# Eight of seventeen tile transposes by DMA, and reciprocal roots issued at the ends of sums

### Which function is being tuned?

```python
# x: (4, 4096, 1024) f32; 8 heads of 128; FFN width 4096
xn = layernorm(x)
v = (xn @ input_weights.T)                        # split into 8 heads
att = einsum('hqk,bhkd->bhqd', probs, v)          # probs: fixed Gaussian band per head,
                                                  # std 1, 2, 4, 8, offset -1, -2, -4, -8
ffn = relu(xn @ w1 + b1) @ w2 + b2
out = x + att @ output_weight.T + ffn
```

### What was edited?

Tiles 9 to 16 are no longer transposed by TensorE and copied by ScalarE. SyncE waits until the last tile load has landed, and for each of these tiles until it is normalised, and issues a transposing DMA from the normalised buffer to `xn`; TensorE's values of the tile wait for that DMA, as does VectorE's next write to the buffer. The bias load and the projection's weight wait for the last of these DMAs. ScalarE's roots stand at other places in its order (up to three tiles ahead); VectorE runs its statistics a tile ahead from tile 5 on; TensorE has five value groups instead of four ahead of tile 4's transposes; the band rows come two tiles later; and the third attention group stands ahead of the first projection.

```diff
+XT = 9
...
+            sync.wait_ge(s_x[NT - 1], 16)
+            for t in range(XT, NT):
+                sync.wait_ge(s_xn, t + 1)
+                sync.dma_start_transpose(
+                    xn.rearrange("p (c n) -> p c n", c=8)[:, :, t * 128:(t + 1) * 128],
+                    xntm[t % 4][:, :]).then_inc(s_xd[t - XT], 16)
+            sync.wait_ge(s_xd[NT - 1 - XT], 16)
             sync.dma_start(b2_sb[:, :], b2t[:, :]).then_inc(s_b2, 16)
...
+            g.wait_ge(s_xd[NT - 1 - XT], 16)
             g.dma_start(wout_sb.rearrange("p (c n) -> p c n", c=8),
...
             def values(i):
-                pe.wait_ge(s_xfm, t + 1)
+                if t < XT:
+                    pe.wait_ge(s_xfm, t + 1)
+                else:
+                    pe.wait_ge(s_xd[t - XT], 16)
...
             def attend(c):
-                    pe.wait_ge(s_xfm, NT)
...
             transposes(3)
-            for i in range(7, 11):
+            for i in range(7, 12):
                 values(i)
             transposes(4)
-            for i in range(11, 16):
+            for i in range(12, 16):
                 values(i)
             for t in range(4, NT):
                 values(2 * t + 8)
-                if t + 1 < NT:
+                if t + 1 < XT:
                     transposes(t + 1)
                 values(2 * t + 9)
             attend(0)
             attend(1)
+            attend(2)
             project(0)
-            attend(2)
+            attend(3)
             project(1)
-            attend(3)
             project(2)
...
             # VectorE, normalise(t)
-                if t >= 4:
+                if 4 <= t < XT + 4:
                     v.wait_ge(s_xt, t - 3)
+                elif t >= XT + 4:
+                    v.wait_ge(s_xd[t - 4 - XT], 16)
...
-            for t in range(6):
+            for t in range(5):
                 stats(t)
                 normalise(t)
-            stats(6)
-            for t in range(6, NT):
+            stats(5)
+            for t in range(5, NT):
                 if t + 1 < NT:
                     stats(t + 1)
                 normalise(t)
...
             # ScalarE
             xn_out(3)
-            for i in range(7, 10):
+            value_out(7)
+            rstd(4)
+            for i in range(8, 12):
                 value_out(i)
-            rstd(4)
-            value_out(10)
             xn_out(4)
-            for i in range(11, 15):
-                value_out(i)
             rstd(5)
+            value_out(12)
+            value_out(13)
+            rstd(6)
+            value_out(14)
             value_out(15)
             for t in range(4, NT):
                 value_out(2 * t + 8)
-                if t == 5:
-                    rstd(6)
-                if 5 <= t < NT - 2:
-                    rstd(t + 2)
-                if t + 1 < NT:
+                if t + 1 < XT:
                     xn_out(t + 1)
+                if t + 3 < NT:
+                    rstd(t + 3)
                 value_out(2 * t + 9)
-                if 8 <= t < 12:
-                    kernel_row(t - 8)
+                if 10 <= t < 14:
+                    kernel_row(t - 10)
```

More of the change, by code:

```diff
@@ L118, in build_nc @@
     s_xt, s_xfm = sem("s_xt"), sem("s_xfm")
+    s_xd = [sem(f"s_xd{t}") for t in range(XT, NT)]
     s_vmm, s_vev = sem("s_vmm"), sem("s_vev")
@@ L408, in _ @@
             att_odd(1)
+            att_odd(2)
             residual(0)
-            att_odd(2)
+            att_odd(3)
             residual(1)
-            att_odd(3)
             residual(2)
```

### What does the profiler show before the change?

How to read it: one execution, slowest core, us unless ns; L and a number is a source line. 1 busy time by engine, 2 the same in 40 slices (tenths; PEclk the granted TensorE clock), 3 DMA queues, 4 the chain that set the end, 5 groups by cost and what they waited for, 6 DMA issues and landing times.

```text
span 608.9 us, 7933 instructions; the slowest of 8 cores (605.0 to 608.9 us)
## 1 busy us (share of the span) xinstructions
PE 592.2 (97%) x3068; PEld 286.8 (47%) x3068; DVE 171.5 (28%) x314; ACT 144.1 (24%) x247; POOL 62.2 (10%) x56
## 2 busy tenths in 40 slices
PE   6779999999999999999999999999999999999997
PEld 6654446554444444444444444444444444444443
DVE  4555734444301221303031211203030211213033
ACT  3444763110032112030302122130303121120300
POOL 8000117970000000000000000000000000000000
PEclk9998999999999999999999999999999999999999
DMA  8990077208980000620800035062000000112033
GB/s 174 251 322 16 2 112 111 56 1 131 150 135 1 0 1 1 88 51 1 139 0 1 0 52 88 0 95 45 0 1 0 1 1 1 72 67 104 34 136 141
DMA packets 17827, 39.31 MB, mean 65 GB/s; under 512 B 1152, under 2 KB 1152, under 8 KB 17792
## 3 DMA queue, kind: packets, MB, share of 16 engines
q0 software_dynamic: 12752, 29.36, 26.4%
q1 hardware_dynamic: 5040, 9.46, 4.2%
HBM read 51.40 MB, written 8.39 MB: 98 GB/s over the span
## 4 chain that ended last, share of the span: by engine, by line
PE 94%; DMA 3%; DVE 1%; issue 1%; POOL 0%; ACT 0%; ACTq 0%; DVEq 0%; POOLq 0%
PE pb L304 36%; PE pb L286 36%; PE pb L228 9%; PE pb L267 9%; DMA acc<-xp 3%; PE pb L249 2%; PE pb L215 1%; DVE xntm L377 0%; POOL win_sb L149 0%; POOL acc L146 0%; ACTq L427 0%; ACT vt L438 0%; DVE st L358 0%; DVE acc L419 0%; DVEq L360 0%
## 5 line engine op out<-in xcount | busy, mean ns | idle before, releaser
L304 PE MATMUL pb<-w2p,hid 128*128 128x512 bf16 x1024 | 223.5, 379 | 0.0
L286 PE MATMUL pb<-xn,w1p 128*128 128x512 bf16 x1024 | 223.5, 379 | 0.0
L419 DVE TENSOR_TENSOR acc<-pb,acc 128x512 f32<-128x512 f32 x128 | 88.5, 692 | 353.5 <-PE pb L304 353.5
L499 ACT ACTIVATE hid<-pb,small_sb 128x512 bf16<-128x512 f32 x128 | 87.9, 687 | 354.8 <-PE pb L286 354.8
L286 PEld LDWEIGHTS pb<-xn,w1p 128*128 128x128 bf16 x1024 | 100.2, 98 | 120.8
L304 PEld LDWEIGHTS pb<-w2p,hid 128*128 128x128 bf16 x1024 | 100.2, 98 | 120.8
L228 PE MATMUL pb<-win_sb,xn 128*128 128x512 bf16 (+1 forms) x336 | 66.0, 347 | 3.5 <-ACT vt L438 1.8
L267 PE MATMUL pb<-wout_sb,att 128*128 128x512 bf16 x256 | 55.7, 379 | 0.0
L228 PEld LDWEIGHTS pb<-win_sb,xn 128*128 128x128 bf16 x336 | 31.9, 100 | 31.1 <-issue 11.9
L267 PEld LDWEIGHTS pb<-wout_sb,att 128*128 128x128 bf16 x256 | 24.9, 98 | 29.5
L196 POOL TENSOR_TENSOR acc<-acc,b_sb 128x1024 f32<-128x1024 f32 x16 | 37.0, 2341 | 0.0
(11 more groups left out here) (33 smaller groups left out, 100.1 us busy)
## 6 DMA issues: line engine op xcount, KB each, us to landing
w1p<-w POOLq DMA_DIRECT2D x4, 2048.0 KB, 16.9
w2p<-w POOLq DMA_DIRECT2D x4, 2048.0 KB, 16.5
out<-acc SPq DMA_DIRECT2D x32, 256.0 KB, 2.4
acc<-xp POOLq DMA_DIRECT2D x15, 512.0 KB, 25.2
win_sb<-wint POOLq DMA_DIRECT2D x4, 512.0 KB, 15.9
wout_sb<-woutt POOLq DMA_DIRECT2D x1, 2048.0 KB, 16.9
acc<-xp SPq DMA_DIRECT2D x1, 512.0 KB, 3.5
xh<-xp POOLq DMA_DIRECT2D x1, 512.0 KB, 35.7
```

Source lines behind the costliest of these rows:

```text
L286: mm = pe.matmul(pb[4 + g1 % 4][:, :], w1p[p % 2][:, col:col + 128], xn[:, dc * TOK + c * 512:dc * TOK + (c + 1) * 512], start=(dc == 0), ...
L304: mm = pe.matmul(pb[g2 % 4][:, :], hid[i % 2][:, b * 512 + tt * 128:b * 512 + (tt + 1) * 128], w2p[p % 2][:, b * 1024 + gq * 512:b * 1024 ...
L419: v.tensor_tensor(dst, pb[g2 % 4][:, :], dst, op=ALU.add).then_inc(s_fin, 1)
L499: sc.activation(hid[i % 2][:, b * 512:(b + 1) * 512], pb[4 + g1 % 4][:, :], AF.Relu, bias=small_sb[:, blk:blk + 1]).then_inc(s_relu, 1)
```

### How fast was the old version?

| | |
|---|---|
| median of three runs | 609.08 us |
| the profiled execution, and its slowest core's span | 610.41 us, 608.9 us |
| PE busy | 592.2 us (97%) |
| DVE / ACT / POOL busy | 171.5 / 144.1 / 62.2 us |
| PE, values (L228) | 336 matmuls, 66.0 us |
| PE, transposes (L215) | 136 matmuls, 11.1 us |
| PE, attention (L249) | 184 matmuls, 14.3 us |
| PE, projection (L267) | 256 matmuls, 55.7 us |
| PE, FFN (L286 and L304) | 2048 matmuls, 447.0 us |
| ACT, copies of the transposed tiles (L432) | 17, 17.0 us |
| `wout_sb` load, issue to landing | 16.9 us |

### What was predicted before the run?

TensorE, busy for 97% of the span, was taken to bound the kernel. The sum was 609.1 - 7.7 - 3.6 + 2 = 599.8 us; predicted 600.0 us, range 596.5 to 611.0.

### Faster or slower?

The kernel now needs 1.1% less time.

The changed kernel took 602.54 us (median of four runs, 601.91 to 603.52) beside 609.57 us of the kernel before. The ratio is 0.9885, with a 95% interval of 0.9862 to 0.9909, so the change made the kernel faster by about 7 us (5.5 to 8.4 us by the interval; 6.5 us beside the 609.08 us of the three other runs). The prediction was 600.0 us, with a range of 596.5 to 611.0.

What follows compares the result with a forecast made beforehand.

Steps and rivals of the forecast that it cites:

- The stands of the early tiles: TensorE's waits before transposing tiles 4 and 6, for late reciprocal roots, and slowed work behind them go: 7.7 us gained.
- The transposes taken off TensorE: Eight tiles' transposes, 0.45 us each, leave TensorE for DMAs of about 4 us that keep pace: 3.6 us gained.
- The weight's lateness: Projection's weight, waiting for the last transposing DMA, lands near 95 us, wanted near 93.5 us: about 2 us lost.
- the strongest slower case of the prediction: Transposing DMAs take about 8 us each, one behind the other; weight lands near 129 us: near 625 us; slower 0.21.

### Why was the prediction right, and where its terms were off?

The time, 602.54 us instead of 609.57, lies within the range around the predicted 600.0, on the side forecast. The main cause is that TensorE no longer stands for late reciprocal roots: tile 3's to tile 8's transposes took 22.18 us instead of 29.53 on one core. The sum was 7.7 + 3.6 - 2 us. Its first term held; the other gain came out larger than forecast (5.16 instead of 3.6 us) and the loss larger still (6.75 instead of 2 us), and these two errors partly cancel, so it is in part luck that the time came so close.

**The stands of the early tiles (7.7 us): right.** TensorE stood 1.96 us before tile 4 and 3.05 to 3.14 us before tile 6, for a reciprocal root that ScalarE had behind other copies, and ran at a granted clock of 0.50 behind the second. After the change these stands are gone, and the stretch from tile 3's to tile 8's transposes is 7.35 us shorter on one and the same core (5.3 us of stands, 1.2 us of lowered clock, the rest the wait for a copy told of below), and 8.5 us on the core that the prediction read. With the roots, VectorE's statistics, TensorE's first value groups and the band rows put back in the old order, and the DMAs, the late weight and the order of attention kept, the kernel took 619.61 us, 17 us above the change and 10 us above the kernel before. The new order is the main cause of the result: with it, and every tile still transposed by TensorE, the kernel took 603.75 us, not told apart from the change's 602.54 (ratios to before 0.9892, 0.9864 to 0.9920, and 0.9885, 0.9862 to 0.9909). Which of the reordered pieces did how much of the early gain, no run took apart.

**The transposes taken off TensorE (3.6 us): the term was right as TensorE's time, but little of it reached the end.** The prediction took 4 us for a transposing DMA from a plain load; it was 3.1 us, and 152 matmuls ran behind the eight DMAs without a break. As placed, the 3.6 us only brought TensorE sooner to a weight that had not landed. Where all attention stood ahead of the projection, so that little or no wait was left, the kernel took 597.71 us with the DMAs and 600.26 us without, a difference of 2.6 us on the slowest cores, though the intervals of the two overlap slightly, and of 3.3 us on the median cores.

**A gain that the prediction did not have.** From tile 8's transposes to the attention the change won 5.16 us, not 3.6. In the old order a root stood ahead of ScalarE's copy of the transposed tile, and TensorE's next tile waited for that copy, 0.19 us each time, for which the profile lists no stand: a tile took 4.09 us, and 3.90 us with the root behind the copy. Putting the root ahead again, with every tile on TensorE, cost 3.4 us (603.67 against 600.26 us), of which these steps and two longer stands for the same copy are 3.0 us.

**The weight's lateness (2 us): the term that was mis-sized.** It cost 6.75 us on the slowest core (1.7 to 7.0 us over the eight): 4.20 us of stand, and 2.44 us in the first projection, whose granted clock stayed at 0.50, the 1.2 GHz level, into the matmuls behind the stand. The prediction had the weight land near 95 us, and it landed near 93.4; what failed is the step to when it was wanted (93.5 us forecast, 89.5 us measured). TensorE was further ahead: on the core that the prediction read, attention began 14.8 us sooner, not 11 us. The clock after such a stand was left out too, though the kernel before showed the same after its stand of 3 us. With 3.5 us more attention ahead of the projection the time fell to 597.71 us.

**Why the weight can't simply come earlier.** Loaded right behind the tiles it removed that stand, and the kernel took 607.93 us: the first transposing DMA ran beside it, took 12.4 us instead of 3.1, and TensorE stood 8.25 us. This is the strongest slower case of the prediction, slow transposing DMAs, in small; it came from the neighbour, not from the DMA itself. (The prediction priced that case near 625 us. Its own numbers give more: the weight landing at 129 us, then the 508 us that followed the projection's start before, less 3.5 us for the attention group moved ahead, is about 633 us, an estimate.) By the Trainium skill, page "DMA: Bandwidth & Descriptors", section "Issuing engines are not separate DMA queues", DMAs of the scalar, sync and gpsimd engines run on the same 16 DMA engines and interleave, whichever engine issued them; these two durations, 12.4 and 3.1 us, agree with it.

What stays open: how the landing time of the weight, 19.9 us instead of 16.9, divides between the bias and the next weight that now run beside it; no run took these apart. The transposing DMAs are not the reason, as without them, and with both loads issued about as late, it was 18.2 to 20.1 us. Not tried either: the weight issued without its 1.70 us of waiting for the last transposing DMA.

### What carries over to other kernels?

When an engine is relieved ahead of a load, look up the landing time of that load and price the wait with the clock behind it: work taken off the bound engine is worth only what the next wait leaves of it. Before moving work to another engine, see what stands ahead of the one small instruction that others wait for; here the order of a root (two steps of 0.2 us) and a 1.0 us copy was worth about as much (3.4 us) as eight transposes (2.6 to 3.3 us). A DMA in the inner chain needs its inputs further ahead by its whole latency (3.1 us here), and DMA engines that are free at that time.

### What was not expected of the hardware?

Transposing 128x1024 bf16 values (256 KB) within on-chip memory took 3.1 us to landing and 1.22 us of the SP queue to issue, where a plain issue took 0.33 us. While one ran in each 4 us, the DMA engines were busy for 0.34 of the time at 66 GB/s:

```profile
54.00:58.00 4.00, 4.00 (x20) 1.86 (x19) 3.55 (x10) 1.75 (x6) 0.00 (x0) 1.00 0.34 66
```

which is 66 / 0.34 = 194 GB/s at full use, an estimate. The Trainium skill, page "DMA: Bandwidth & Descriptors", section "Latency and other measured facts", gives 261 GB/s as the effective bandwidth of a transposing DMA with a non-contiguous middle dimension, as the writes to `xn` have it here; this case's estimate is lower.

The same length of stand did not always cost the clock. Ahead of the first projection core 7 stood 3.87 us and kept 1.00, core 5 stood 3.50 us and fell to 0.50 (64 matmuls in 13.97 and 16.65 us); core 6, which stood 1.58 us, kept it. The windows right behind the stands, core 5 and then core 7:

```profile
95.00:98.00 3.00, 3.00 (x8) 1.06 (x7) 0.69 (x1) 0.00 (x0) 3.00 (x2) 0.50 1.12 167
95.00:98.00 3.00, 3.00 (x15) 1.37 (x14) 1.38 (x2) 0.00 (x0) 3.00 (x2) 1.00 1.16 145
```

Why the two differ, no run shows. This is part of why the cores' spans differ, 594.6 to 600.3 us.
